# Sums written straight into the rows, both preludes as group pipelines, and a second message pass in units of four slots

### Which function is being tuned?

```python
x = x + gin(_layernorm(x), edge_index, ...)           # first layer
x = x + gat_experts(_layernorm(x), ...)               # second layer
# third layer: _L1_gnn_ref
h = _layernorm(x); norm = max(deg, 1) ** -0.5
m = norm * (h @ W.T + b)
x = x + norm * segment_sum(m[src], dst)
# fourth layer: _L1_ffn_ref, 8 experts, the 2 best are used for all rows
h = _layernorm(x)
logits = mean(h, axis=rows) @ Wr + br                 # then softmax, scale, softmax, top 2
out = sum(top_w[e] * (gelu(h @ W1[e] + b1[e]) @ W2[e] + b2[e]) for e in top_2)
x = x + _layer_norm(out + h, gamma, beta)
```

### What was edited?

The second pass gets units of four slots and eight units to a lap, 416 slots in all. Two products of 256 columns share a PSUM bank. It has no accumulator: one VectorE instruction multiplies a product by norm and adds it to X. stage_add goes away, as does the clearing of the accumulator by ScalarE in stage_gat. The bucket numbers of four slots are packed into one word, made beside those of three. In the prelude of stage_gat the relu of a group is two instructions of 128 x 640 in place of ten of 128 x 128. The prelude of stage_moe becomes a pipeline over groups of five tiles, written out without a loop: VectorE takes the statistics of the next group while ScalarE works on this one, ScalarE normalises two of five tiles, and the row means come from the accumulating output of ScalarE's copies in place of VectorE's reductions. The experts' first weights are loaded ahead of the second ones, and nothing waits for all of them together.

```diff
+UNIT2 = 4
+RING2 = 8
+ITERS2 = -(-MAXSLOTS // (UNIT2 * RING2))
+SLOTS2 = ITERS2 * UNIT2 * RING2
+SLOTSP = max(SLOTS + AHEAD * UNIT, SLOTS2 + AHEAD * UNIT2)
+assert SLOTS2 <= SLOTS
...
+                        pv = pk2[:, :].rearrange("p (q k) -> p q k", k=UNIT2)
+                        bv = bkt_j[0:1, 0:SLOTS2].rearrange("p (q k) -> p q k", k=UNIT2)
+                        step(V.tensor_copy(pv[:, :, 0], bv[:, :, UNIT2 - 1]))
+                        for k in range(UNIT2 - 2, -1, -1):
+                            step(V.scalar_tensor_tensor(pv[:, :, 0], pv[:, :, 0], 32.0, bv[:, :, k], ALU.mult, ALU.add))
+                        V.tensor_copy(slot_bkt2[:, :], pv[:, :, 0])
...
-        def message_pass(tag, acc, sort=None, gin=None):
+        def message_pass(tag, acc=None, sort=None, gin=None):
+            unit_of, ring, iters, bkt_of = (UNIT, RING, ITERS, slot_bkt) if sort else (UNIT2, RING2, ITERS2, slot_bkt2)
...
+                wide = D if acc is None else RW
...
-                ps = tmp.enter_context(nc.psum_tensor(tag + "_ps", [P, 2 * UNIT, 512], f32))
+                ps = tmp.enter_context(nc.psum_tensor(tag + "_ps", [P, 2 * UNIT if sort else UNIT2, 512], f32))
+                sums_of = lambda u, k: ps[:, (u % 2) * UNIT + k, 0:RW] if sort else ps[:, (u % 2) * (UNIT2 // 2) + k // 2, k % 2 * D:(k % 2 + 1) * D]
...
                         def lap(i):
-                            for u in range(RING):
-                                w = dve.value_load(slot_bkt[0:1, bass.ds(i * RING + u, 1)], min_val=0, max_val=(1 << 15) - 1)
-                                one_hots((u + AHEAD) % RING, i * RING + (u + AHEAD + 1))
-                                bkt = [w % 32, (w // 32) % 32, w // 1024]
-                                for k in range(UNIT):
+                            for u in range(ring):
+                                w = dve.value_load(bkt_of[0:1, bass.ds(i * ring + u, 1)], min_val=0, max_val=(1 << (5 * unit_of)) - 1)
+                                one_hots((u + AHEAD) % ring, i * ring + (u + AHEAD + 1))
+                                bkt = [(w // 32 ** k) % 32 if k < unit_of - 1 else w // 32 ** k for k in range(unit_of)]
+                                for k in range(unit_of):
                                     b = nc.s_assert_within(bkt[k], 0, NT - 1, skip_runtime_bounds_check_because="a slot's bucket is one of NT")
-                                    to = acc[:, bass.ds(b * RW, RW)]
+                                    made = sums_of(u, k)
                                     dve.drain()
                                     if k == 0:
-                                        dve.wait_ge(s_mm, i * RING + (u + 1))
-                                    last = nc.vector.tensor_tensor(to, to, ps[:, (u % 2) * UNIT + k, 0:RW], ALU.add)
+                                        dve.wait_ge(s_mm, i * ring + (u + 1))
+                                    if acc is None:
+                                        last = nc.vector.scalar_tensor_tensor(tile_of(X, b), made, norm[:, bass.ds(b, 1)], tile_of(X, b),
+                                                                              ALU.mult, ALU.add)
+                                    else:
+                                        to = acc[:, bass.ds(b * RW, RW)]
+                                        last = nc.vector.tensor_tensor(to, to, made, ALU.add)
                                 last.then_inc(s_acc, 1)
...
                         def relu(g):
-                            for i in range(g * GT, (g + 1) * GT):
-                                if i >= GT:
-                                    act.wait_ge(s_xt, i - GT + 1)
-                                for m in range(KD):
-                                    last = nc.scalar.activation(str_[:, i % GT, m * P:(m + 1) * P], HT[:, m, i * P:(i + 1) * P],
-                                                                ACT.Relu, bias=bn2[:, 1, m:m + 1], scale=bn2[:, 0, m:m + 1])
-                                last.then_inc(s_r2, 1)
+                            if g:
+                                act.wait_ge(s_xt, g * GT)
+                            for m in range(KD):
+                                last = nc.scalar.activation(str_[:, :, m * P:(m + 1) * P],
+                                                            HT[:, m, g * GN:(g + 1) * GN].rearrange("p (t r) -> p t r", r=P),
+                                                            ACT.Relu, bias=bn2[:, 1, m:m + 1], scale=bn2[:, 0, m:m + 1])
+                            last.then_inc(s_r2, 1)
...
                         def back(g):
+                            pe.wait_ge(s_r2, g + 1)
                             for i in range(g * GT, (g + 1) * GT):
-                                pe.wait_ge(s_r2, i + 1)
...
-                            nc.scalar.activation(acc[:, q * per:(q + 1) * per], zero_col[:, 0:1].to_broadcast([P, per]), ACT.Copy)
...
-        def stage_add(acc):
-
-            accv = acc[:, :].rearrange("p (t d) -> p t d", d=RW)
-            s_sc, s_ad = sem("add_scaled"), sem("add_added")
-            DG = 3
-            with nc.Block() as block:
-                @block.vector
-                def _(dve):
-                    with dve.Fori(0, DG) as g:
-                        for k in range(GT):
-                            i = g * GT + k
-                            nc.vector.scalar_tensor_tensor(tile_of(X, i), accv[:, bass.ds(i, 1), 0:D].rearrange("p a b -> p (a b)"),
-                                                           norm[:, bass.ds(i, 1)], tile_of(X, i), ALU.mult, ALU.add)
-                        dve.drain()
-                        for k in range(GT):
-                            row_stats(g * GT + k)
-                    for g in range(DG, NG):
-                        dve.wait_ge(s_ad, g - DG + 1)
-                        for k in range(GT):
-                            row_stats(g * GT + k)
-
-                @block.scalar
-                def _(act):
-                    for g in range(DG, NG):
-                        for k in range(GT):
-                            i = g * GT + k
-                            last = nc.scalar.activation(accv[:, i, 0:D], accv[:, i, 0:D], ACT.Copy, scale=norm[:, i:i + 1])
-                        last.then_inc(s_sc, 1)
-
-                @block.gpsimd
-                def _(pool):
-                    for g in range(DG, NG):
-                        tl = slice(g * GT, (g + 1) * GT)
-                        pool.wait_ge(s_sc, g - DG + 1)
-                        nc.gpsimd.tensor_tensor(X[:, tl, :], X[:, tl, :], accv[:, tl, 0:D], ALU.add).then_inc(s_ad, 1)
...
-                        for j in range(2):
-                            e = sp.value_load(topi[0:1, j:j + 1], min_val=0, max_val=NE1 - 1)
-                            sp.dma_start(w1[:, j, :, :], a["L1_ffn_W1"][bass.ds(e, 1)].rearrange("o (c p) f -> p (o c) f", p=P)).then_inc(s_ld, 16)
-                            sp.dma_start(w2[:, j, :, :], a["L1_ffn_W2"][bass.ds(e, 1)].rearrange("o (c p) f -> p (o c) f", p=P)).then_inc(s_ld, 16)
+                        es = [sp.value_load(topi[0:1, j:j + 1], min_val=0, max_val=NE1 - 1) for j in range(2)]
+                        for j, e in enumerate(es):
+                            sp.dma_start(w1[:, j, :, :], a["L1_ffn_W1"][bass.ds(e, 1)].rearrange("o (c p) f -> p (o c) f", p=P)).then_inc(s_w1[j], 16)
                             with nc.allow_non_contiguous_dma(reason="bias by feature"):
-                                sp.dma_start(b1[:, j, :], a["L1_ffn_b1"][bass.ds(e, 1)].rearrange("o (c p) -> p (o c)", p=P)).then_inc(s_ld, 16)
-                            sp.dma_start(b2[:, j, :], a["L1_ffn_b2"][bass.ds(e, 1)].to_broadcast([P, D])).then_inc(s_ld, 16)
-                        sp.wait_ge(s_ld, 16 * 8)
+                                sp.dma_start(b1[:, j, :], a["L1_ffn_b1"][bass.ds(e, 1)].rearrange("o (c p) -> p (o c)", p=P)).then_inc(s_w1[j], 16)
+                        for j, e in enumerate(es):
+                            sp.dma_start(w2[:, j, :, :], a["L1_ffn_W2"][bass.ds(e, 1)].rearrange("o (c p) f -> p (o c) f", p=P)).then_inc(s_w2, 16)
+                            sp.dma_start(b2[:, j, :], a["L1_ffn_b2"][bass.ds(e, 1)].to_broadcast([P, D])).then_inc(s_w2, 16)
...
+                        def row_sums(g):
                             for k in range(GT):
+                                V.bn_stats(stats[:, g * GT + k, :], X[:, g * GT + k, :])
+                            dve.drain()
+
+                        def moments(g):
+                            sl = slice(g * GT, (g + 1) * GT)
+                            mean_e, sq_e, mean_o, sq_o = (stats[:, sl, k] for k in (1, 2, 4, 5))
+                            V.tensor_tensor(sq_e, sq_e, sq_o, ALU.add)
+                            V.tensor_tensor(mv[:, sl, 0], mean_e, mean_o, ALU.add)
+                            step(V.tensor_tensor(mean_e, mean_e, mean_o, ALU.subtract))
```

(175 more changed lines are left out.)

9 lines of the change are left out of this document (5 added, 4 removed).

### What does the profiler show before the change?

The page is one execution under the profiler, slowest core; times in us unless marked ns, Lnnn a source line. Parts: engine busy times, 40 slices in busy tenths (PEclk is TensorE's granted clock), DMA queues, the critical chain, the costliest instruction groups (busy, mean ns, idle before and its releaser), DMA issues. The chain is left out here.

```text
span 2094.2 us, 27382 instructions
## 1 busy us (share of the span) xinstructions
PE 1653.6 (79%) x5830; PEld 1031.1 (49%) x5830; DVE 1153.6 (55%) x3492; ACT 783.7 (37%) x2169; POOL 1136.2 (54%) x1182
## 2 busy tenths in 40 slices
PE   0357777777778977999999856889988988836997
PEld 0145544444444555777777734333333433324776
DVE  6666655555545343566565576555555555583434
ACT  0059998888824454323323225100000000021222
POOL 1477777777760003777777441777777777710000
PEclk9789999999999965999999977555565566557999
DMA  4233333333330031222222212333333333311000
GB/s 138 59 105 105 105 105 105 104 105 104 105 90 0 2 92 37 77 76 55 76 64 66 51 53 88 99 105 104 105 105 105 105 105 105 105 18 46 25 13 24
DMA packets 88302, 164.08 MB, mean 78 GB/s; under 512 B 30339, under 2 KB 53620, under 8 KB 88244
## 3 DMA queue, kind: packets, MB, share of 16 engines
q0 software_dynamic: 50976, 117.06, 20.6%
q1 hardware_dynamic: 37268, 46.39, 6.7%
HBM read 142.38 MB, written 20.98 MB: 78 GB/s over the span
## 5 line engine op out<-in xcount | busy, mean ns | idle before, releaser
L796 POOL DMA_INDIRECT mp_rows<-rows_table,mp_idx x840 | 809.1, 963 | 326.1 <-issue 278.4
L845 PE MATMUL mp_ps<-mp_rows,mp_hot 128*128 128x257 f32 x1680 | 733.2, 540 | 225.9 <-DMA mp_rows<-rows_table,mp_idx 167.9
L845 PEld LDWEIGHTS mp_ps<-mp_rows,mp_hot 128*128 128x128 f32 x1680 | 339.0, 242 | 611.4 <-DMA mp_rows<-rows_table,mp_idx 403.6
L829 DVE TENSOR_TENSOR acc<-acc,mp_ps 128x257 f32 x840 | 355.3, 423 | 341.9 <-PE mp_ps L845 189.4
L1371 POOL DMA_INDIRECT gat_edge_room<-gat_src_table,gat_ix x288 | 282.7, 981 | 96.9 <-issue 96.3
L815 DVE TENSOR_SCALAR mp_hot<-iota,mp_drel 128x128 f32<-128x128 f32 x864 | 212.1, 307 | 126.8 <-issue 121.9
L771 ACT COPY mp_drel<-slot_dst 128x3 f32 (+1 forms) x280 | 52.0, 186 | 542.5 <-PE mp_ps L845 454.5
L1855 PE MATMUL gat_ps<-ex_w,ex_hh 128*128 128x256 f32 x800 | 188.5, 388 | 0.2 <-DVE ex_yo L1577 0.2
L1814 PE MATMUL ex_ps<-acc,H 128*128 (+1 forms) x640 | 184.9, 443 | 0.7 <-ACT ex_hh L1413 0.7
L1855 PEld LDWEIGHTS gat_ps<-ex_w,ex_hh 128*128 128x128 f32 x800 | 149.0, 192 | 19.5 <-DVE ex_yo L1577 0.8
L1413 ACT ACTIVATE ex_hh<-ex_ps,ex_b 128x640 f32<-128x640 f32 x80 | 63.3, 793 | 251.6 <-PE ex_ps L1814 251.4
(11 more groups left out here) (420 smaller groups left out, 1547.9 us busy)
## 6 DMA issues: line engine op xcount, KB each, us to landing
mp_rows<-rows_table,mp_idx POOLq DMA_INDIRECT x840, 2.7
expert_outputs<-ex_yo SPq DMA_DIRECT2D x16, 640.0 KB, 3.0
gat_edge_room<-gat_dst_rows SPq DMA_DIRECT2D x18, 512.0 KB
gat_edge_room<-gat_src_table,gat_ix POOLq DMA_INDIRECT x288, 2.4
rows_table<-H SPq DMA_DIRECT2D x5, 640.0 KB, 3.9
rows_table<-ex_w SPq DMA_DIRECT2D x5, 640.0 KB, 3.3
X<-in_x SPq DMA_DIRECT2D x1, 3072.0 KB
gat_edge_room<-expert_outputs SPq DMA_DIRECT2D x1, 2560.0 KB, 8.6
```

Source lines behind the costliest of these rows:

```text
L796: pool.indirect_dma_start(out=rows[:, k, 0:D], out_offset=None, in_=rows_d, in_offset=bass.IndirectOffsetOnAxis(ap=idx[:, k:k + 1], axis=0 ...
L829: last = nc.vector.tensor_tensor(to, to, ps[:, (u % 2) * UNIT + k, 0:RW], ALU.add)
L845: last = nc.tensor.matmul(ps[:, (u % 2) * UNIT + k, 0:RW], hot[:, u * UNIT + k, :], rows[:, u * UNIT + k, :], start=True, stop=True)
```

### What were the times without the change?

| What | Value |
|---|---|
| Median of 3 runs | 2097.82 us (2094.72 to 2097.82) |
| The profiled execution's own time | 2096.02 us |
| Span of its trace | 2094.2 us |
| TensorE (PE) matmul busy | 1653.6 us (79%) |
| VectorE (DVE) busy | 1153.6 us (55%) |
| ScalarE (ACT) busy | 783.7 us (37%) |
| GpSimd (POOL) busy | 1136.2 us (54%) |
| Gathers of both passes, POOL, 840 | 809.1 us busy, 963 ns each |
| Sums of both passes, DVE, 840 | 355.3 us busy, 423 ns each |

### What happened to the run time?

Change in run time: -1.2%.

The changed kernel took 2071.64 us (median of 4 runs, 2070.36 to 2076.15) against 2097.2 us for the kernel before (median of 4, 2094.72 to 2097.82): a ratio of 0.9884, with a 95% interval of 0.9867 to 0.9902. That is 25.6 us less, inside the range that was given. The profiled execution has a span of 2070.5 us, with 2094.2 us before; the mean granted clock is 0.832 in both.

The account below looks back on a forecast made before the run. The prediction took four successive stages, each with its own limit (GpSimd's gathers in the second pass), and added -4.4, -10.8, -5, -7 and 0 to -1 us to about -27.5 us, hence 2070 us, range 2058 to 2085 us.

Parts of the forecast that it names:

- Second pass, -4.4 us: Second message pass, bound by GpSimd's gathers: 416 gathers in place of 420 save 5.0 us, the end gives 0.6 us back.
- the fourth sum at the end: End of the second pass: one more sum in the last unit was to give 0.6 us back.
- The forecast's way to end slower: Second pass: new sums stretch VectorE's unit to about 5.4 us, so VectorE paces it; about 2116 us; chance of slower 0.07.
- From the last sum to the row means, -10.8 us: stage_add's start to the finished mean: 40.8 us becomes an estimated 30 us, shared between VectorE and ScalarE, ScalarE the slower.
- Expert weights, -5 us: First weight load's issue to the expert matmuls: 11.0 us becomes about 6 us with first weights loaded first.
- Prelude of stage_gat, -7 us: stage_gat's prelude, paced by ScalarE: a group's relu falls from 3.95 to about 1.6 us, for three groups on the path.
- Clearing the accumulator, 0 to -1 us: ScalarE's clearing of the accumulator in stage_gat lies beside other work, so dropping it saves 0 to 1 us.
- the step that added up only the four stages in which code was changed: Whole kernel: four stages follow one another where the change acts, each with its own limit; their differences sum to about -27.5 us.

Follow-up runs that it names:

- the tail alone: The changed kernel with everything taken back but the sums into the rows and the pipeline of stage_moe's prelude, in units of three slots: 2093.78 us, ratio 0.9983.

### Why the prediction came out right, though one cost was missing

The kernel went from 2097.2 to 2071.64 us mainly because the stretch between the second pass and the row means became 12.2 us shorter. The wide relu gave 7.5 us, the second pass and the wait for the experts' weights 4.6 us each, and a late start of GpSimd, which the forecast did not have, took 7 us back.

**Second pass, -4.4 us: right in size, but its two terms were not.** The forecast was 5.0 us for four gathers fewer, and 0.6 us back for the fourth sum at the end. The pass went from 532.15 to 527.58 us, by 4.57 us. From the first gather to the last it became 4.4 us shorter (523.68 to 519.28 us), not 5.0 us, since the mean interval went from 1.2498 to 1.2513 us. From the last gather to the end of the last sum it took 8.3 us after 8.5 us, so the fourth sum at the end does not show. That the total fits is luck in part. The forecast's way to end slower, that VectorE would take over with three register addresses for each sum, did not happen (its 5.4 us for a unit was the author's estimate, with no row behind it): the sums moved apart by 0.1 to 0.2 us, but a wait of about 0.7 us for TensorE is left in each unit of 5.0 us. The price given for that case was also added up wrongly: 104 times 0.4 us on top of 2070 us are 2112 us and not 2116 us. The wider unit gave little beside its four gathers: with the new sums in units of three slots and 420 gathers the pass took 533.4 us, 5.8 us more, of which four gathers are 5.0 us.

**From the last sum to the row means, -10.8 us: right, somewhat small.** This is the largest gain and the main cause of the measured outcome: 41.3 us became 29.1 us, by 12.2 us, and 29.0 us in a kernel that kept only the new sums and the new prelude of stage_moe. The scaling and adding moved into the shadow of the gathers, and the statistics, normalising and transposes that are left run on two engines at once. ScalarE is the slower of the two, as forecast: VectorE waits for its square roots, and a group takes 4.2 us.

**Expert weights, -5 us: right in size, for another reason.** The wait from the first issue to the first matmul fell from 11.0 to 6.4 us, by 4.6 us. The forecast had the landing of the first weights as its new end. They had landed 2.3 us ahead of the matmuls. In the trace the matmuls start 1.18 us after the issue of the eighth load has ended, released by the entry of the next block; in a kernel with one unused GpSimd addition more it was 1.17 us again, where the issuing took 0.7 us less and the whole wait was 0.7 us shorter (5.74 us). So by the traces the end of the issuing and the barrier behind it set the start. No run tried fewer issues ahead of the barrier.

**Prelude of stage_gat, -7 us: right.** 55.29 us became 47.84 us, by 7.45 us, and with the relu by tile put back alone it was 55.30 us and the kernel took 2079.69 us. The two wide instructions took 1.74 us, not the 1.6 us that the author estimated with no row behind it.

**Clearing the accumulator, 0 to -1 us: it was 0.** Between the first and the fifth square root of that stage lie 49.94 us before and 50.01 us after. ScalarE had slack there: it waited 2.0 to 3.3 us for VectorE ahead of each of the later square roots before the change, and 3.2 to 4.5 us after it. The part ahead of the second pass got shorter by 2.2 us in all, mostly in smaller shifts at the start and the end of stage_gat's loop that no run took apart.

**What was missing: the step that added up only the four stages in which code was changed.** The sum of those terms came out at -28.8 us, more than the -27.5 us that were forecast. Against it stands a cost at the start, +6.95 us, in a stage whose code is the same: GpSimd's first iota (it writes index numbers that all later stages wait for) starts at 8.04 us where it started at 1.09 us, 7.1 us after its MODIFY_POOL_CONFIG where it was 0.1 us. By the author's reading the additions of the removed stage_add had left GpSimd in the state that iota needs; the 6.7 us between their own configuration instruction and the first of them lay in the middle of the kernel, beside other work: the additions ended at 1857.83 us, ahead of VectorE's statistics of those rows at 1859.47 us. Shown by experiment: with one unused GpSimd addition beside the expert matmuls the iota is back at 1.09 us and the kernel takes 2066.51 us; with only the new sums and the new prelude of stage_moe kept the iota is at 8.63 us, and 12.3 us of gain in the tail become 3.3 us in the total (2093.78 against 2097.05 us). That the total lay within 2 us of the forecast is partly luck: gains that were not forecast, 2.2 us ahead of the second pass and 1.4 us more in the tail, stand against the missing cost, and between the two traces the gain is 23.7 us, where the medians have 25.6 us.

### What carries over to other kernels?

A stage that is taken out can lengthen the start of the next execution, here by 6.95 us (the first iota at 8.04 us in place of 1.09 us): compare the first ten microseconds of both traces also where no line changed, and look for MODIFY_POOL_CONFIG ahead of GpSimd's operations. Where its first operation starts late, try one unused addition late in the program, beside work that does not need GpSimd: here the iota was back at 1.09 us with it, and the median went from 2071.64 to 2066.51 us. In a pass that one engine paces by a steady interval, count that engine's instructions first: here a gather started every 1.25 us, four gathers fewer are 5.0 us, and the second pass became 4.57 us shorter. Work of other engines can be tried under such a pass where a wait is left in their rounds: here VectorE's sums went from 0.42 to 0.48 us each, waits of 0.72 us on average were left (78 from 1400 to 1800 us), and the mean interval of the gathers went only from 1.2498 to 1.2513 us.

### What did the runs show of the hardware?

- What GpSimd ran late in an execution shows at the start of the next. The first iota follows MODIFY_POOL_CONFIG by 0.1 us (1.0 to 1.09 us) in the two kernels where tensor_tensor is the last operation with such an instruction, and starts at 8.04, 7.69 and 8.63 us, 7.1, 6.8 and 7.8 us after that instruction, in the three kernels without an addition behind the all-reduce and the gathers. An addition at 1878 us cannot move an iota at 1.09 us of its own execution, so it is the execution before that tells. The traces have no such instruction at the memsets at 0.26 us (0.25 us in the tail alone), the gathers and the copies.
- While GpSimd's two additions of stage_add ran (1852.29 to 1857.83 us), five of VectorE's instructions took 5.71 us that took 2.05 us just before (timeline before the change). The two of them that ran beside the additions took 1.68 and 2.92 us, and the three that started after the additions 0.47 us each; VectorE's statistics at 1851.94 us, which also ran beside the additions for most of their time, took 1.73 us as before. No run took one of the two engines away to see what the overlap itself cost:

```profile
1849.72 2.05 DVE L1904 SCALAR_TENSOR_TENSOR X<-acc,norm,X  x5
...
1853.59 5.71 DVE L1904 SCALAR_TENSOR_TENSOR X<-acc,norm,X  x5
```

- ScalarE's copies with an accumulating output are two instructions each in the trace, the copy of 128 x 128 and a read of the accumulator, and a pair starts every 0.25 us (timeline after the change):

```profile
1848.47 0.28 ACT L2066 ACTIVATE moe_ht<-moe_pt 128x128 f32<-128x128 f32 x1
1848.63 0.21 ACT L2066 ACTIVATION_READ_ACCUMULATOR moe_ht<-moe_pt 128x1 f32 x1
1848.72 0.28 ACT L2066 ACTIVATE moe_ht<-moe_pt 128x128 f32<-128x128 f32 x1
```
